# Weight products ahead of the hops, in a graph network on one core

## What was changed

The Chebyshev weights W are split by rows into W0, W1, W2. The three products h @ (W0 - W2) + b, h @ W1 and h @ W2 are made in one 288 column matmul a block, ahead of the adjacency build, into a tile in A's space; three transfers of 1200 KB in rows of 384 bytes then place the first in H and the second in G and in DRAM (the DRAM copy serves a branch for long windows of edges). The first hop takes the third product and is added to G, the second takes G and is added to H. In the first hop the two halves become two 96 column matmuls into the same sum. In SAGE, h @ W_neigh is split into halves and hopped, and the sums are added to h @ W_self + b in H, or to X in the last layer. The two halves are added one after the other by VectorE with the degree factor. The operands of hops 2 and 4 lie in HL, those of hops 3 and 5 in G's space. The scales of the f16 halves come from the largest weights, and no longer from the largest value of the layer. The dense layer of a group stands after three of the five blocks of the next group's hop. The diff, cut to its core (declarations of semaphores and tiles, and the branch for long windows, are left out):

```diff
+            sp.wait_ge(s_q0, J)
+            sp.wait_ge(s_rows_d, 16)
+            sp.wait_ge(s_keys_d, 32)
+            sp.dma_start(G[:, :, :], cheb[:, :, 1, :]).then_inc(s_place, 16)
+            sp.dma_start(H[:, :, :], cheb[:, :, 0, :]).then_inc(s_place, 16)
+            sp.dma_start(q1_d.rearrange("p (j d) -> p j d", d=D), cheb[:, :, 1, :]).then_inc(s_place, 16)
...
+            def turn_first(b):
+                if b % GR == 0:
+                    pe.wait_ge(s_h0, b // GR + 1)
+                if b >= 3:
+
+                    pe.wait_ge(s_q0, b - 2)
+                pe.transpose(first_slot(b)[0:D, 0:P], H[:, b, :], ident[:, :]).then_inc(s_t0, 1)
+
+            pe.wait_ge(s_ones0, 1)
+            pe.wait_ge(s_w02, 1)
+            for b in range(J):
+                if b % GR == 0:
+                    turn_first(b)
+                if b % GR != GR - 1:
+                    turn_first(b + 1)
+                pe.wait_ge(s_x0, b + 1)
+                pe.matmul(first_slot(b)[:, P:P + 3 * D], turned0[0:D + 1, b % 3, :],
+                          wdense[:, 0:3, :].rearrange("p m n -> p (m n)"), start=True, stop=True).then_inc(s_m0, 1)
...
-                mm = pe.matmul(PS[b % 4][:, 0:2 * D], by_slot[:, :, b, j], HL[:, j, :],
-                               start=(j == 0), stop=(j == J - 1))
+                for k in range(2):
+                    mm = pe.matmul(PS[b % 4][:, 0:D], by_slot[:, :, b, j], HL[:, j, k * D:(k + 1) * D],
+                                   start=(j == 0 and k == 0), stop=(j == J - 1 and k == 1))
...
+                operand = other if k in (3, 5) else parts
...
-                    if b == 0 and j % GR == 0:
+                    if b == 0 and j % GR == 0 and k < 4:
                         pe.wait_ge(s_split, NG * k + j // GR + 1)
+                    if b == 0 and j % GR == 0 and k >= 4:
+                        pe.wait_ge(s_dep, group_done(k, j // GR))
...
-                    mm = pe.matmul(PS[b % 5][:, 0:2 * D], by_slot[:, :, b, j], HL[:, j, :],
+                    mm = pe.matmul(PS[b % 5][:, 0:2 * D], by_slot[:, :, b, j],
+                                   operand[:, j, :, :].rearrange("p k d -> p (k d)"),
...
+            inputs = {k: (H,) for k in (2, 3, 4, 5)}
+            used = {2: (wedge[:, 0, :],), 3: (wedge[:, 1, :],),
+                    4: (wdense[:, 0:2, :].rearrange("p m n -> p (m n)"),),
+                    5: (wdense[:, 2:4, :].rearrange("p m n -> p (m n)"),)}
             pe.wait_ge(s_padT, 1)
-            dense(blocks_of(*((0, g) for g in range(NG))), inputs, used)
             pe.wait_ge(s_w1, 6 * 16)
-            for r in range(NG + 2):
-                if r < NG:
-                    hop(1, r)
-                if r:
-                    dense(blocks_of(*round_groups(r)), inputs, used)
+            hop(1, 0)
+            for r in range(1, NG):
+                hop(1, r, 0, 3)
+                dense(blocks_of((2, r - 1)), inputs, used)
+                hop(1, r, 3, GR)
+            dense(blocks_of((2, NG - 1)), inputs, used)
             edges(0)
...
-            for g in range(NG):
-                hop(3, g)
-            pe.wait_ge(s_w3, 6 * 16)
-            for k in (4, 5):
-                if k == 5:
-
-                    pe.wait_ge(s_top, 1)
-                    pe.transpose(PS[7][0:1, 0:P], top[:, NG:NG + 1], ident[:, :]).then_inc(s_topT, 1)
-                    pe.wait_ge(s_top, 2)
-                    pe.matmul(PS[6][:, 0:2], ones_row, top[0:1, NG:NG + 2], start=True, stop=True
-                              ).then_inc(s_topT, 1)
-                for r in range(NG + 1):
-                    if r < NG:
-                        hop(k, r)
-                    if r:
-                        dense(blocks_of((k, r - 1)), inputs, used)
+
+            pe.wait_ge(s_top, 1)
+            pe.matmul(PS[7][:, 0:4], all_one[0:D + 1, :], weight_top, start=True, stop=True).then_inc(s_topT, 1)
+            pe.wait_ge(s_bounds, 1)
+            hop(3, 0)
+            for k in (3, 4):
+                for r in range(1, NG):
+                    hop(k, r, 0, 3)
+                    dense(blocks_of((k + 1, r - 1)), inputs, used)
+                    hop(k, r, 3, GR)
+                hop(k + 1, 0, pieces=range(NG - 1))
+                dense(blocks_of((k + 1, NG - 1)), inputs, used)
+                hop(k + 1, 0, pieces=range(NG - 1, NG))
+            for r in range(1, NG):
+                hop(5, r)
...
+            def chebyshev_high(k, source):
+                for b in range(J):
+                    act.activation(HL[:, b, 0:D], source[:, b, :], ACT.Copy, scale=factor[:, 2 * k, b:b + 1]
+                                   ).then_inc(s_hi0, 1)
+
+            def first_products(g):
+
+                for b in range(g * GR, (g + 1) * GR + 1):
+                    if b < (g + 1) * GR:
+                        act.wait_ge(s_t0, b + 1)
+                        if b >= 3:
+                            act.wait_ge(s_m0, b - 2)
+                        act.activation(turned0[0:D, b % 3, :], first_slot(b)[0:D, 0:P], ACT.Copy).then_inc(s_x0, 1)
+                    if b > g * GR:
+                        act.wait_ge(s_m0, b)
+                        act.activation(cheb[:, b - 1, :, :].rearrange("p m d -> p (m d)"),
+                                       first_slot(b - 1)[:, P:P + 3 * D], ACT.Copy).then_inc(s_q0, 1)
 
...
+            act.wait_ge(s_ones0, 1)
             root(0)
             act.wait_ge(s_half, 1)
             for g in range(1, NG):
+                first_products(g - 1)
                 root(g)
-                count_signs(g - 1)
-            for a in range(NG - 1, WG):
+                if g >= 2:
+                    count_signs(g - 2)
+            first_products(NG - 1)
+            for a in range(NG - 2, WG):
                 count_signs(a)
             on_request(small[:, 3, 0:J], small[:, 2, 0:J], ACT.Sqrt)
             on_request(factor[:, 5, :], factor[:, 4, :], ACT.Sqrt)
-            split(0, G)
-
-
+            act.wait_ge(s_scaled, 1)
+            chebyshev_high(0, cheb[:, :, 2, :])
...
-            def sums(k, g):
-
-                for b in range(g * GR, (g + 1) * GR):
+            def add_sums(k, g, total, by, first=0, last=GR):
+
+                for b in range(g * GR + first, g * GR + last):
                     dve.wait_ge(s_hmm, J * k + b + 1)
-                    dve.tensor_reduce(G[:, b, :], PS[b % 5][:, 0:2 * D].rearrange("p (k d) -> p d k", k=2),
-                                      AX.X, ALU.add).then_inc(s_hsum, 1)
-                dve.wait_ge(s_hsum, 5 + J * k + (g + 1) * GR)
+                    dve.scalar_tensor_tensor(total[:, b, :], PS[b % 5][:, 0:D], factor[:, by, b:b + 1], total[:, b, :],
+                                             ALU.mult, ALU.add).then_inc(s_half_sum, 1)
+                    halves[0] += 1
+                    dve.wait_ge(s_half_sum, halves[0])
+                    dve.scalar_tensor_tensor(total[:, b, :], PS[b % 5][:, D:2 * D], factor[:, by, b:b + 1],
...
+            def chebyshev_low(k, source):
+                for b in range(J):
+                    dve.wait_ge(s_hi0, k * J + b + 1)
+                    lo = dve.scalar_tensor_tensor(HL[:, b, D:2 * D], source[:, b, :], factor[:, 2 * k, b:b + 1],
+                                                  HL[:, b, 0:D], ALU.mult, ALU.subtract)
+                    if b % GR == GR - 1:
+                        lo.then_inc(s_split, 1)
+
+            chebyshev_low(0, cheb[:, :, 2, :])
...
             def first_sum(b):
                 dve.wait_ge(s_hmm, b + 1)
-                dve.tensor_reduce(G[:, b, :], PS[b % 4][:, 0:2 * D].rearrange("p (k d) -> p d k", k=2),
-                                  AX.X, ALU.add).then_inc(s_hsum, 1)
-
-
+                dve.scalar_tensor_tensor(G[:, b, :], PS[b % 4][:, 0:D], factor[:, 1, b:b + 1], G[:, b, :],
+                                         ALU.mult, ALU.add).then_inc(s_hsum, 1)
...
-            dve.wait_ge(s_hsum, 5 + J)
-            for g in range(NG):
-                scale(group(G, g), group(G, g), factor[:, 1, :], g).then_inc(s_din, 1)
-            dve.wait_ge(s_w0, 32)
-            dve.tensor_tensor(wdense[0:D, 0, :], wdense[0:D, 0, :], wdense[0:D, 2, :], ALU.subtract
-                              ).then_inc(s_w02, 1)
-            for g in range(NG):
-                dve.wait_ge(s_din, g + 1)
-                v(scale(group(HL, g)[:, :, 0:D], group(G, g), factor[:, 0, :], g))
-                for j in range(g * GR, (g + 1) * GR):
-                    last = dve.scalar_tensor_tensor(HL[:, j, D:2 * D], G[:, j, :], factor[:, 0, j:j + 1],
-                                                    HL[:, j, 0:D], ALU.mult, ALU.subtract)
-                last.then_inc(s_split, 1)
...
-            for r in range(NG + 2):
-                if r < NG:
-                    sums(1, r)
-                    scale(group(G, r), group(G, r), factor[:, 2, :], r).then_inc(s_din, 1)
-                if 1 <= r <= NG:
```

(153 more changed lines are left out.)

162 lines of the change are left out of this document (94 added, 68 removed).

## The computation

```python
h = relu(layernorm(x))                       # Chebyshev, K = 3, two hops
d = clip(deg, 1) ** -0.5
X1 = -d * hop(h * d)
X2 = -2 * d * hop(X1 * d) - h
x = x + relu(concat(h, X1, X2) @ W + b)
h = relu(layernorm(x))                       # two edge layers, max over the incoming edges
for W_msg, W_edge, W_root, b in both_layers:
    h = leaky_relu(segment_max(h[src] @ W_msg + edge_attr @ W_edge, dst) + h @ W_root + b)
x = x + h
h = relu(layernorm(x))                       # two hops with self loops, c = (deg + 1) ** -0.5
for _ in range(2):
    h = c * hop(h * c) + h / (deg + 1)
x = x + h
h = relu(layernorm(x))                       # two SAGE layers
h = relu(h @ W_self1 + (hop(h) / max(deg, 1)) @ W_neigh1 + b1)
x = x + h @ W_self2 + (hop(h) / max(deg, 1)) @ W_neigh2 + b2
```

## Baseline

| what | value |
|---|---|
| median of 3 runs | 1411.18 us (1408.44 to 1414.49) |
| profiled execution, time and span | 1416.3 us, 1414.5 us |
| mean granted TensorE clock | 0.926 of full speed |
| TensorE busy | 1181.5 us, 84% |
| VectorE busy | 1015.8 us, 72% |
| ScalarE busy | 246.7 us, 17% |
| GpSimd busy | 629.5 us, 45% |
| chain that ended last, by engine | TensorE 60%, VectorE 13%, GpSimd 10%, issue 8%, DMA 6% |
| the chain's largest lines | edge layers L691 29%, hops L627 19%, GpSimd's gathers L455 8%, dense layers L663 4% |

### One profiled run, no edit

The page is one execution under the profiler, slowest core; times in us unless marked ns, Lnnn a source line. Parts: engine busy times, 40 slices in busy tenths (PEclk is TensorE's granted clock), DMA queues, the critical chain, the costliest instruction groups (busy, mean ns, idle before and its releaser), DMA issues.

```text
span 1414.5 us, 53625 instructions
## 1 busy us (share of the span) xinstructions
PE 1181.5 (84%) x21105; PEld 1140.1 (81%) x21105; DVE 1015.8 (72%) x3169; ACT 246.7 (17%) x528; POOL 629.5 (45%) x646
## 2 busy tenths in 40 slices
PE   0079989959999999999279999999996088979898
PEld 0068889839999999998269999999995088979798
DVE  7699943559989989889328999988896664652322
ACT  0477731240000000000140000000000000001211
POOL 4500000007777777777537777777775600000000
PEclk9999979969999999999559999999998589989999
DMA  5400060023545455454223555454554610000000
GB/s 134 114 1 2 2 253 35 15 62 108 153 133 146 139 141 149 132 147 128 85 67 98 154 151 141 147 145 134 144 156 134 229 52 1 2 1 1 1 8 29
DMA packets 58916, 137.06 MB, mean 97 GB/s; under 512 B 16268, under 2 KB 18813, under 8 KB 57309
## 3 DMA queue, kind: packets, MB, share of 16 engines
q1 hardware_dynamic: 37804, 100.43, 20.2%
q0 software_dynamic: 21040, 35.63, 12.4%
HBM read 81.96 MB, written 54.04 MB: 96 GB/s over the span
## 4 chain that ended last, share of the span: by engine, by line
PE 60%; DVE 13%; POOL 10%; issue 8%; DMA 6%; ACT 2%; DVEq 1%; POOLq 0%; ACTq 0%; SPq 0%
PE psall L691 29%; PE psall L627 19%; POOL A L455 8%; PE psall L663 4%; DMA A<-y_d,idx_ring 3%; PE psall L683 3%; DVE X L1211 3%; DVE X L1210 3%; POOL HL L455 3%; DVE A L1003 2%; PE psall L644 2%; DVE A L986 2%; PE psall L558 2%; DVE G L938 1%; DMA A<-dst_rows,weights 1%
## 5 line engine op out<-in xcount | busy, mean ns | idle before, releaser
L455 POOL DMA_INDIRECT A<-y_d,idx_ring x546 | 541.8, 992 | 218.3 <-issue 197.0
L691 PE MATMUL psall<-HL,A 128*128 128x96 f16 x14300 | 623.5, 207 | 0.0
L691 PEld LDWEIGHTS psall<-HL,A 128*128 128x128 f16 x14300 | 616.0, 98 | 5.1 <-DVE A L986 0.3
L986 DVE TENSOR_SCALAR A<-A 128x768 f16<-128x768 f16 (+1 forms) x1300 | 430.2, 356 | 20.7 <-PE psall L691 18.7
L627 PE MATMUL psall<-HL,A 128*128 128x192 f16 x3125 | 269.4, 251 | 56.4 <-DMA A<-lent_d 42.5
L627 PEld LDWEIGHTS psall<-HL,A 128*128 128x128 f16 x3125 | 268.0, 139 | 57.1 <-DMA A<-lent_d 42.8
L1003 DVE SCALAR_TENSOR_TENSOR A<-A,reset 128x96 f32<-128x96 f32 x546 | 168.5, 309 | 1.0
L969 DVE TENSOR_REDUCE G<-psall 128x96 f32<-128x192 f32 x125 | 43.5, 356 | 167.0 <-PE psall L627 165.9
L994 DVE TENSOR_TENSOR A<-psall,A 128x288 f32<-128x288 f32 x208 | 81.3, 410 | 59.7 <-DMA A<-y_d,idx_ring 54.2
L802 ACT ACTIVATE idx_ring<-src_i 128x16 int32 (+1 forms) x54 | 11.5, 216 | 643.6 <-DMA A<-y_d,idx_ring 643.6
L569 PE MATMUL psall<-X 128*128 128x125 f16 x640 | 57.9, 240 | 46.4 <-DVE X L1211 46.0
(11 more groups left out here) (189 smaller groups left out, 695.4 us busy)
## 6 DMA issues: line engine op xcount, KB each, us to landing
run_d<-A SPq DMA_DIRECT2D x104, 384.0 KB
A<-in_edge_attr SPq DMA_DIRECT2D x54, 256.0 KB
A<-in_src_t SPq DMA_DIRECT2D x28, 384.0 KB
A<-in_src_t SPq DMA_DIRECT2D x28, 320.0 KB
A<-y_d,idx_ring POOLq DMA_INDIRECT x546
lent_d<-A SPq DMA_DIRECT2D x1, 8352.5 KB, 27.8
A<-lent_d SPq DMA_DIRECT2D x5, 1670.5 KB, 6.7
X<-in_x SPq DMA_DIRECT2D x2, 1200.0 KB, 6.1
```

The source lines that it names most:

```text
L455: return pool.indirect_dma_start(out=dest, out_offset=None, in_=table, in_offset=bass.IndirectOffsetOnAxis(ap=index, axis=0))
L691: mm = pe.matmul(bank[q][:, i * D:(i + 1) * D], pick[:, j, a, :], parts[:, j, k, :], start=False, stop=(j == J - 1 and k == 1 and i == Q - 1))
L986: return dve.tensor_scalar(pick[:, j, 0:picks, :].rearrange("p a e -> p (a e)"), own_slot[:, z, 0:picks, :].rearrange("p a e -> p (a e)"), ...
```

## Forecast, written ahead of the run

The prediction took TensorE, with bubbles around it, to set the pace where the change acts. It summed -45 - 21 + 9 = -57 us to 1354 us, likeliest 1355 us, range 1337 to 1378 us.

## Timing with the edit

Faster: a run takes 1.3% less time than it did.

The changed kernel takes 1392.8 us (median of 4 runs, 1392.02 to 1395.11) beside 1409.81 us for the kernel before in the same runs: a ratio of 0.9871 with a 95% interval of 0.9844 to 0.9897. It is 17 to 18 us faster, where 56 us were forecast. The profiled execution has a span of 1390.6 us, 23.9 us under the 1414.5 us of before; the profiled execution of before, at 1416.3 us, was itself slower than the timed ones, so the spans show more gain than the medians.

A forecast was written before the change was run, and what follows sets the result against it.

The forecast's parts named there:

- 45 us gained between the adjacency build and the edge layers: End of adjacency build to first edge matmul: 85 us in place of 130.6, so 45 us less, wholly on the path.
- 21 us gained in the last four hops: Kernel's end, from 1137.10 us: about 253 us in place of 274.4 for four hops, 21 us less.
- 9 us lost ahead of the build: Ahead of the build: 25 products sharing ScalarE with sign counting, and three partly hidden placements, delay it by 9 us.
- the strongest doubt of the forecast: Small-piece placements at a sixth of long rows' rate hold the build 70 us more, ending about 1425 us; slower: 0.03.
- The hop with its dense layers: Second Chebyshev hop: 52 us, carrying only one dense layer, about 3 us in each of four rounds.
- the tail behind it: After the second Chebyshev hop, before the edge layers: a shorter tail, about 17 us.
- the dense work between the rounds: Last four hops: dense work put at 10 x 3.5 = 35 us.
- The gaps between the hops: Last four hops: gaps put at 7 us; alternate operand buffers close those behind hops three and four.
- At the start: Start of the last four hops: a slow start put at 3 us.

## Looking back

### Why the prediction was wrong

**What stood and what failed.** Three terms were forecast: 45 us gained between the adjacency build and the edge layers, 21 us gained in the last four hops, and 9 us lost ahead of the build. The mechanism of the gains was right. The term of the loss was mis-sized: it measured 42.7 us. Of these, 23.4 us are the late start that the 9 us stood for, and 19.3 us are a slower build and first hop, which the forecast put at nothing without a reason. With 42.7 in place of 9 the sum of -57 us becomes -23. That this is near the 23.9 us between the spans is in part luck: 5.6 us of these lie in the edge layers, which the change does not touch, and the medians are only 17 to 18 us apart.

**The main cause.** The change loses ahead of the second Chebyshev hop nearly all that it gains in it. Build and first hop end at 229.8 us where they ended at 187.1, so that the edge layers start at 316.7 in place of 317.7 us. With the products left out and the first hop's single matmul put back, the edge layers started at 288.4 us and the kernel took 1370.8 us in place of 1392.8.

**The build, which the forecast took as unchanged.** The first hop now multiplies its high and low halves in two matmuls of 96 columns, each of which loads the same adjacency tile. That would be the same price if columns alone set it. But the adjacency tile is read in steps of 1250 bytes (25 x 25 f16), and the load of such a tile sets the distance of the short matmuls: 62 ns each, 124 ns for both halves, in place of 84 ns for the one of 192 columns. With a contiguous weight tile in its place they ran at 43 ns, and build and first hop took 114.0 us beside 132.5 with the strided tiles and 113.3 in the kernel before. The first hop runs inside the build, which VectorE paced before with little to spare for TensorE (36.98 of 40 us busy in the middle of it); now TensorE paces it, and VectorE makes 28 one-hot tiles in 40 us where it made 32. Put alone into the kernel before, the split made it 1427.4 us beside 1411.2 (ratio 1.0141), with 18.5 us more in build and first hop. Put back to one matmul in the changed kernel, it gave 7.9 us of the whole time, and build and first hop took 119.9 us. The low clock at the start of the build is no cause: the build's matmuls of 125 columns took 305 ns in its first 22 us in the kernel before too, and 220 ns later. The 6.6 us above 113.3 fit VectorE's two additions a block in that run (5.7 us for nine blocks in 40 us beside 3.5 us of reductions for ten); this is argued from the trace, not tested.

The Trainium skill, in "TensorE: Matmul & The Clock Gate", section "Back-to-back issue gap", says that in a stream of weight loads and matmuls the spacing is set by both operations. The 62 and 43 ns agree: the two streams differ in the weight tile alone. In "SBUF — State Buffer", under "Door 1: The DMA port swizzle", it says that consecutive accesses within a line of 16 bytes run at full bandwidth and that each new line costs; here every element of the strided tile lies in a line of its own, and the recorded load of 157 ns, against 97 ns of the contiguous tile, agrees.

**The products, 9 us in the forecast with the placements.** The first one-hot came 23.4 us later. The forecast named the right things, the 25 products that share ScalarE with the sign counts and the placements that the build waits for, but gave the products no length of their own. They have one: the products begin at 39 us, a group of five takes 9.5 us in turn with the sign counts, and the last ends at 80 us, 20 us after the last gather was issued. Leaving the products out moved the first one-hot from 97.3 to 80.3 us and the kernel from 1392.8 to 1377.9. TensorE had a granted clock of 0.67 from 39 to 87 us, mostly the lower of its two levels (1.2 GHz), and idle matmuls in its waits, which raised that to 0.86, brought the first one-hot 7.3 us forward. The forecast had not asked at what clock the products would run.

**The placements, the strongest doubt of the forecast.** The way to a slower kernel was that three transfers in rows of 384 bytes hold the build by 70 us more. They took 16.8 us together (forecast 20 to 25), the slowest 12.1 us for 1200 KB, beside 6.1 us for a load of that size in long rows, and ended as the splitting ended. In the changed kernel they cost nothing that can be read, but leave no slack either. With the products left out they started at 58.5 us, while the last gathers were under way, and the last gather landed in 6.8 us in place of 3.2.

**The gain behind the build, 45 us forecast, 43.7 measured.** The stretch shrank from 130.6 to 86.9 us (forecast 85). The first dense layer ahead of the hop is gone: the hop starts 4.3 us after the build in place of 29.8, which is 25.5 of the 43.7 us. And a round carries one dense layer in place of two: 13.9 us in place of 16.4. The hop with its dense layers took 69.2 us (forecast 64) and the tail behind it 13.4 us (forecast 17); that these two misses nearly cancel is luck. This stretch is the larger part of what the change is worth. It is read from the two traces; no run took this part of the change alone.

**The last four hops, 21 us forecast, 17.0 measured.** They take 257.4 us in place of 274.4 (forecast 253). Splitting the neighbour product ahead of the hop ended the dense round after the last hop: from its last matmul to the end pass 0.7 us in place of 8.3. The alternate buffers let the third and the fourth of these hops begin right behind the one ahead, where 8.0 and 13.5 us had stood; this too is read from the traces and not tested alone. The forecast was 4 us too low because of the dense work between the rounds: ten places of 3.5 us, 35 us, were forecast, and 42.5 were measured. The gaps between the hops were 3.1 us in place of 7. At the start, where VectorE is not through with the layer ahead, 14.5 us pass over the first 125 matmuls in place of 10.3, that is 4.2 us where 3 had been taken.

**What stays open.** 6.5 of the 23.4 us of late start remained with the products left out: 2.3 us because the gathers were issued later, 3.6 us because the last one landed slowly beside the placements, 0.6 us for the rest. This is read from the trace, and no run varied it. How the products' share, 17.0 us by that run, divides between ScalarE's copies and TensorE is known only for the clock, at least 7.3 us. The edge layers vary by some 6 us from trace to trace, so that a gain at their start arrives at the end only to within that.

### What to carry to other kernels

Work moved ahead of a bottleneck is free only if the stage that takes it has slack on every engine of its round trip; here TensorE and ScalarE took turns for 41 us, mostly at half clock. Before a matmul is split by columns, look at how its weights lie: read in strides, two halves cost 124 ns here where the whole cost 84, and contiguous halves cost 86. Look at the margin of the engine that is second in a stage: TensorE was busy for 37 of 40 us beside VectorE's 40, that is 1.16 us for each of 32 one-hot tiles, and the split adds 40 ns (124 - 84) to each of the 7.8 adjacency tiles that the first hop takes for each of the build's 80 one-hot tiles (625 / 80), 0.31 us. That makes 1.47 us beside VectorE's 1.25, and 1.43 were measured (40 us over 28 tiles).

### What the runs showed of the hardware

A 96 column f16 matmul with weights in steps of 1250 bytes came every 62 ns, with contiguous weights every 43 ns, both at a granted clock of 1.00; with 192 columns the strided tile came every 84 ns.

With the products, TensorE was busy for 29.74 of the 48 us from 39 to 87 us, in short pieces with waits between, at a granted clock of 0.67. With idle matmuls in the waits it was 0.86.

At the start of the build the granted clock misleads. In the first 22 us from the first one-hot it reads 0.50 in the changed kernel, and 1.00 in the kernel before and with the products left out, where TensorE had been nearly idle (4.64 of 48 us). But the same matmuls of the build take 305 ns in all three, and 220 ns in the kernel before from 100 to 118 us. These are their groups (line, engine, operation, tile, form and count, then busy us and mean ns of one), in the kernel before from 74 to 96 us, in the changed kernel from 97.3 to 119.3, with the products left out from 80.3 to 102.3, and in the kernel before from 100 to 118:

```profile
L569 PE MATMUL psall<-X 128*128 128x125 f16 x141 | 18.0, 305 | 41.6 <-DVE X L1211 41.6
```

```profile
L613 PE MATMUL psall<-X 128*128 128x125 f16 x139 | 17.8, 305 | 21.7 <-issue 18.7 <-DVE X L1310 2.9
```

```profile
L594 PE MATMUL psall<-X 128*128 128x125 f16 x139 | 17.9, 305 | 46.3 <-DVE X L1285 46.3
```

```profile
L569 PE MATMUL psall<-X 128*128 128x125 f16 x120 | 9.4, 220 | 1.4 <-DVE X L1211 1.4
```

So TensorE was at the lower level (1.2 GHz) at the start of the build in all three, and the time of a matmul is the surer sign of it. It cost nothing there: VectorE was busy for all 22.00 us in all three, with 38 instructions in each.
